# Attention and expert layer on one core: outputs scaled by GpSimd, a block passage without store waits, two shared tiles between row tiles

**Trace summary.** How to read it: one execution, slowest core, us unless ns; L and a number is a source line. 1 busy time by engine, 2 the same in 40 slices (tenths; PEclk the granted TensorE clock), 3 DMA queues, 4 the chain that set the end, 5 groups by cost and what they waited for, 6 DMA issues and landing times. The chain is left out here.

```text
span 844.4 us, 16274 instructions
## 1 busy us (share of the span) xinstructions
PE 731.9 (87%) x5776; PEld 356.6 (42%) x5776; DVE 535.2 (63%) x858; ACT 444.3 (53%) x853; POOL 441.4 (52%) x416
## 2 busy tenths in 40 slices
PE   2457999999999999999946998969999999999995
PEld 1221232222222322222214665636666666666662
DVE  8978999999999999999645575422332332333222
ACT  3534888888888888888843331202333333333321
POOL 5646998999899999998400006521222222222220
PEclk9999999999999999999987999979999999999999
DMA  7584454544445554444346115752444445444327
GB/s 249 153 240 138 131 154 137 143 136 136 129 133 139 139 153 131 149 136 122 100 137 225 50 51 215 248 178 53 87 76 92 86 76 96 81 79 98 76 39 248
DMA packets 86171, 110.55 MB, mean 131 GB/s; under 512 B 42072, under 2 KB 53912, under 8 KB 86032
## 3 DMA queue, kind: packets, MB, share of 16 engines
q1 hardware_dynamic: 67856, 59.50, 25.4%
q0 software_dynamic: 17664, 49.77, 22.0%
q10 hardware_dynamic: 576, 0.26, 0.1%
HBM read 63.60 MB, written 49.17 MB: 134 GB/s over the span
## 5 line engine op out<-in xcount | busy, mean ns | idle before, releaser
L438 DVE TENSOR_REDUCE nmax<-psM 128x2 f32<-128x1024 f32 x256 | 300.8, 1219 | 22.9 <-PE psM L324 22.7
L533 ACT ACTIVATE pr<-psS 128x512 f32<-128x512 f32 x512 | 276.2, 592 | 68.9 <-PE psS L347 66.5
L358 PE MATMUL psO<-pr,va 128*32 128x256 f32 x2048 | 164.3, 393 | 9.0 <-ACT ot L549 8.2
L851 POOL DMA_INDIRECT sum_scratch<-yo,num x39 | 60.7, 1558 | 206.1 <-ACT yo L1026 189.2
L913 PE MATMUL psH<-W,xh 128*128 (+1 forms) x440 | 137.9, 320 | 3.6 <-issue 2.2
L913 PE MATMUL psU<-W,xh 128*128 (+1 forms) x440 | 138.1, 321 | 0.0
L324 PE MATMUL psM<-ks,qs 48*128 48x512 f16 x512 | 107.6, 401 | 27.6 <-DVE ob L452 20.1
L1090 DVE SCALAR_TENSOR_TENSOR gg<-psU,gg 128x352 f32<-128x352 f32 x55 | 28.8, 524 | 145.5 <-ACT gg L1008 145.5
L1008 ACT ACTIVATE gg<-psH 128x352 f32<-128x352 f32 x55 | 25.5, 464 | 169.1 <-PE psU L913 169.1
L347 PE MATMUL psS<-qs,ks 49*128 49x512 f16 x512 | 105.8, 387 | 0.0
L939 PE MATMUL psY<-W,gh 128*128 (+1 forms) x330 | 98.3, 379 | 6.4 <-issue 2.8
(11 more groups left out here) (138 smaller groups left out, 859.6 us busy)
## 6 DMA issues: line engine op xcount, KB each, us to landing
wst<-in_L_ffn_w_dram POOLq DMA_DIRECT2D x32, 352.0 KB, 3.7
slots_in_scratch<-zrow POOLq DMA_DIRECT2D x32, 322.5 KB, 4.7
xt<-slots_in_scratch SPq DMA_DIRECT2D x39, 258.0 KB, 3.0
q_scratch<-W SPq DMA_DIRECT2D x24, 256.0 KB
qs<-q_scratch SPq DMA_DIRECT2D x64, 96.0 KB, 2.6
xr<-sum_scratch SPq DMA_DIRECT2D x19, 256.0 KB, 5.1
W<-in_x_dram SPq DMA_DIRECT2D x16, 256.0 KB, 8.3
ob<-in_x_dram SPq DMA_DIRECT2D x32, 128.0 KB, 2.9
```

The costliest lines, as they stand in the source:

```text
L358: last = nc.tensor.matmul(psO[32 * g:32 * g + 32, cols], va[:, u // UN * ST + t, k * VW:k * VW + 32], pr[:, t % 2, g, cols], start=(t == 0 ...
L438: nc.vector.tensor_reduce(to, psM[:, at % 2], AX.X, ALU.max, negate=True).then_inc(s_mfree, 1)
L533: nc.scalar.activation(pr[:, t % 2, g], psS[at % 3][:], ACT.Exp, scale=SCALE / Q_SCALE).then_inc(s_sfree, 1)
L851: nc.gpsimd.indirect_dma_start(out=sum_d, out_offset=bass.IndirectOffsetOnAxis(ap=num[:, r % 4].bitcast(U32), axis=0), in_=yo[:, (K_ROUTED ...
```

**Timings so far.**

| what | value |
|---|---|
| median of 3 runs | 845.95 us (842.56 to 846.1) |
| profiled execution | 846.13 us, span 844.4 us, mean granted clock 0.976 |
| PE busy | 731.9 us, 87% |
| DVE busy | 535.2 us, 63% |
| ACT busy | 444.3 us, 53% |
| POOL busy | 441.4 us, 52% |

**Task.**

```python
x = x + attention(layernorm(x), ctx, ctx)      # 32 query heads of 16, 8 key/value heads
xt = layernorm(x)
scores = sigmoid(xt @ gate_w.T)                # 8 experts
top_scores, top_idx = top_k(scores, 2)         # normalised, times 2.5
routed = sum over the 2 experts of  weight * (silu(xt @ w1[e]) * (xt @ w3[e])) @ w2[e]
shared = (silu(xt @ sw1) * (xt @ sw3)) @ sw2
out = x + routed + shared
```

**Change tried.** Four things are done together.

- The scaling and adding of a unit's output go to GpSimd. ScalarE copies the transposed output from PSUM to an SBUF buffer `on`, of which there is one; VectorE inverts the sums there; GpSimd multiplies by the inverse and adds. GpSimd does unit u after piece 9 + 2u of the weights, and units 27 to 31 after the last piece.
- The fills of the slot table are 16 of half a row instead of 32 of a quarter row, one after every third piece.
- The first block no longer ends with a wait for its stores (`yo`, which holds `on` and `ob`, and the store semaphores live through both blocks; the loads of the last rows wait instead). The square root of the first 12 tiles' variances is taken at the end of the first block.
- In the last block one shared tile follows every eighth row tile, so two instead of four, and 11 instead of nine early shared tiles come after the row tiles. Row tiles 0 and 1 are normalised before the statistics of the last four.

```diff
+            on = flat_yo[:, D:D + ST * G * VW].rearrange("p (t g c) -> p t g c", t=ST, g=G)
+            ob = flat_yo[:, 0:2 * ST * G * HD].rearrange("p (i t c) -> p i t c", i=2, t=ST)
...
                     store(UNITS - 1)
-                    for i in range(2):
-                        sp.wait_ge(s_store[i], 16 * (UNITS // 2))
...
-                    def normalise(u):
-                        at = m_at["out", u]
-                        dve.wait_ge(s_mready, at + 1)
-                        o = psM[:, at % 2, 0].rearrange("p (t g c) -> p t g c", t=ST, g=G)
-                        to = ob[:, u % 2].rearrange("p t (g d) -> p t g d", g=G)
-                        nc.vector.reciprocal(rec[:], o[:, :, :, HD]).then_inc(s_rec, 1)
-                        dve.wait_ge(s_rec, u + 1)
-                        nc.vector.tensor_tensor(o[:, :, :, 0:HD], o[:, :, :, 0:HD],
-                                                rec[:].unsqueeze(3).to_broadcast([P, ST, G, HD]),
-                                                ALU.mult).then_inc(s_scaled, 1)
-                        dve.wait_ge(s_scaled, u + 1)
-                        dve.wait_ge(s_x[u % 2], 16 * (u // 2 + 1))
-                        nc.vector.tensor_tensor(to, to, o[:, :, :, 0:HD], ALU.add).then_inc(s_mfree, 1)
+                    def invert_sums(u):
+                        dve.wait_ge(s_ofree, u + 1)
+                        if u:
+                            dve.wait_ge(s_scaled, u)
+                        nc.vector.reciprocal(rec[:], on[:, :, :, HD]).then_inc(s_rec, 1)
...
+                    def take_out(u):
+                        at = m_at["out", u]
+                        act.wait_ge(s_mready, at + 1)
+                        if u:
+                            act.wait_ge(s_ob, u)
+                        o = psM[:, at % 2, 0].rearrange("p (t g c) -> p t g c", t=ST, g=G)
+                        nc.scalar.activation(on, o[:, :, :, 0:VW], ACT.Copy).then_inc(s_ofree, 1)
...
                                 if u:
                                     copy_out(u - 1)
+                            if t == 2 and u:
+                                take_out(u - 1)
                     copy_out(UNITS - 1)
+                    take_out(UNITS - 1)
+                    act.wait_ge(s_mv2, PRE)
+                    nc.scalar.activation(sdev[:, 0:PRE], mv2[:, 0:PRE, 1], ACT.Sqrt, bias=eps2[:]).then_inc(s_sdev, 1)
...
+                    LEAD = 9
...
+                    def normalise(u):
+                        pool.wait_ge(s_rec, u + 1)
+                        o = on[:, :, :, 0:HD]
+                        nc.gpsimd.tensor_tensor(o, o, rec[:].unsqueeze(3).to_broadcast([P, ST, G, HD]),
+                                                ALU.mult).then_inc(s_scaled, 1)
+                        pool.wait_ge(s_scaled, u + 1)
+                        pool.wait_ge(s_x[u % 2], 16 * (u // 2 + 1))
+                        to = ob[:, u % 2].rearrange("p t (g d) -> p t g d", g=G)
+                        nc.gpsimd.tensor_tensor(to, to, o, ALU.add).then_inc(s_ob, 1)
...
                     for p in range(PIECES):
                         split(p)
                         if p + 2 < PIECES:
                             fetch(p + 2)
-                        if p % 2 == 0:
-                            fill(p // 2)
+                        if p % 3 == 0 and p // 3 < 2 * E:
+                            fill(p // 3)
+                        if p >= LEAD and (p - LEAD) % 2 == 0:
+                            normalise((p - LEAD) // 2)
+                    for u in range((PIECES - 1 - LEAD) // 2 + 1, UNITS):
+                        normalise(u)
...
-            FEED = NT // ST
+            NU = 2
+            FEED = NT // NU
...
-                    for i in range(ST):
-                        q = job_of[i]
+                    for q in range(NT):
+                        k, at = divmod(q, FEED)
                         turn_x(q + 1)
-                        logits(q, False)
-                        up(i)
-                        turn_x(q + 2)
-                        logits(q + 1, True)
-                        turn_x(q + 3)
-                        turn_g(i)
-                        logits(q + 2, True)
-                        turn_x(q + 4)
-                        logits(q + 3, True)
-                        if i < ST - 1:
-                            down(i)
+                        if at == 3:
+                            turn_g(k)
+                        logits(q, at != 0)
+                        if at == 0:
+                            up(k)
+                        if at == 5 and k < NU - 1:
+                            down(k)
...
-                    norm(1)
...
+                    norm(1)
+                    low(0)
+                    norm(2)
+                    low(1)
                     for n in range(PRE, NT):
                         stats(n)
```

More of the change, by code:

```diff
@@ L107, in xattn_ffn_kernel @@
         W2 = sb(whole, "W2", [P, E + 1, HC, 2, D], F16)
+        yo = sb(whole, "yo", [P, 2, D], F32)
+        s_store = [sem(whole, f"b_store{i}") for i in range(2)]
+        sdev = sb(whole, "sdev2", [P, NT], F32)
+        eps2 = sb(whole, "eps2", [P, 1], F32)
         mv2 = sb(whole, "mv2", [P, NT, 2], F32)
@@ L129, in xattn_ffn_kernel @@
             stage = early(1, B * NPART * BLK * S, F16).rearrange("p (b a k s) -> p b a k s", b=B, a=NPART, k=BLK)
-            identh = sb(st, "identh", [P, P], F16)
+            identh = early(0, P, F16)
             bst = sb(st, "bst", [P, 4, 6], F32)
@@ L135, in xattn_ffn_kernel @@
             warm = sb(st, "warm", [P, 1], F32)
-            sdev = sb(st, "sdev", [P, 4], F32)
+            sdev_a = sb(st, "sdev", [P, 4], F32)
             rstd = sb(st, "rstd", [P, 4], F32)
@@ L148, in xattn_ffn_kernel @@
             w_scale = sb(st, "w_scale", [P, 1], F32)
-            zrow = sb(st, "zrow", [P, 2, ROW // 4], F32)
-            ob = sb(st, "ob", [P, 2, ST, G * HD], F32)
+            zrow = sb(st, "zrow", [P, ROW // 2], F32)
+            flat_yo = yo[:].rearrange("p i d -> p (i d)")
+            on = flat_yo[:, D:D + ST * G * VW].rearrange("p (t g c) -> p t g c", t=ST, g=G)
+            ob = flat_yo[:, 0:2 * ST * G * HD].rearrange("p (i t c) -> p i t c", i=2, t=ST)
             gwf = ot[:, 0:DC * E].rearrange("p (c e) -> p c e", e=E)
@@ L171, in xattn_ffn_kernel @@
             s_x = [sem(st, f"b_x{i}") for i in range(2)]
-            s_store = [sem(st, f"b_store{i}") for i in range(2)]
             s_sready, s_sfree, s_mready, s_mfree = (sem(st, f"b_{n}") for n in ("sready", "sfree", "mready", "mfree"))
@@ L176, in xattn_ffn_kernel @@
             s_pre = [sem(st, f"b_pre{i}") for i in range(3)]
-            s_pv, s_ocopy, s_rec, s_scaled = (sem(st, f"b_{n}") for n in ("pv", "ocopy", "rec", "scaled"))
+            s_pv, s_ocopy, s_ofree, s_rec, s_scaled, s_ob = (
+                sem(st, f"b_{n}") for n in ("pv", "ocopy", "ofree", "rec", "scaled", "ob"))
             s_w = [sem(st, f"b_w{i}") for i in range(2)]
@@ L212, in xattn_ffn_kernel, with wait_bank @@
             m_item("out", UNITS - 1)
+            m_key = {at: key for key, at in m_at.items()}
+            max_at, read = {}, 0
+            for at in range(len(m_at)):
+                if m_key[at][0] == "max":
+                    read += 1
+                    max_at[m_key[at]] = read
+            def wait_bank(engine, at):
+                if at < 2:
+                    return
+                if m_key[at - 2][0] == "max":
+                    engine.wait_ge(s_mfree, max_at[m_key[at - 2]])
+                else:
+                    engine.wait_ge(s_ofree, m_key[at - 2][1] + 1)
             def rows_of(h):
@@ L264, in store @@
                         b, k = u // UN, u % UN
-                        sp.wait_ge(s_mfree, m_at["out", u] + 1)
+                        sp.wait_ge(s_ob, u + 1)
                         dst = sum_d[(b + 1) * S:(b + 2) * S, k * G * HD:(k + 1) * G * HD]
@@ L295, in _ @@
                             load_x(u)
-                        if u >= UNITS - 2:
-                            load_pre(6 * (u - UNITS + 2))
+                        if u == UNITS - 2:
+                            load_pre(0)
+                            load_pre(3)
+                        if u == UNITS - 1:
+                            load_pre(9)
                         if u:
                             store(u - 1)
-                        if u >= UNITS - 2:
-                            load_pre(6 * (u - UNITS + 2) + 3)
+                        if u == UNITS - 2:
+                            load_pre(6)
                     store(UNITS - 1)
-                    for i in range(2):
-                        sp.wait_ge(s_store[i], 16 * (UNITS // 2))
                 @block.tensor
@@ L319, in max_scores @@
                             pe.wait_ge(s_load[n], LOADS * (u // NSLOT + 1))
-                        if at >= 2:
-                            pe.wait_ge(s_mfree, at - 1)
```

(112 more changed lines are left out.)

9 lines of the change are left out of this document (3 added, 6 removed).

**After the run.** Run time went up by 4.5%.

The changed kernel takes 882.51 us (median of four runs, 881.42 to 887.48) against 845.33 us before: a ratio of 1.0447, with a 95% interval of 1.0419 to 1.0475. It is slower by 37 us; the forecast was 861 us with a range of 842 to 878. Runs of one kernel that lie more than 1.5% above its fastest are not set against another kernel.

A forecast was written before the change was run, and what follows sets the result against it. GpSimd, splitting weights without pause, was taken to bound attention: 324.6 us of pieces and fills, then 40.5 of scalings, put the last output near 473 us, plus 32. Less 17 given back, net plus 15: 861 us, range 842 to 878.

The forecast's parts named there:

- GpSimd starts late: Attention's start: unit 0, ready near 93 us, is scaled only after piece 9 ends near 127 us.
- Attention then runs at GpSimd's pace: Attention after unit 0: ScalarE's copy waits for GpSimd through one buffer; 27 scalings put unit 26 near 434.7 us.
- the allowance for gaps: GpSimd's scaling of a unit: 1.5 us, two operations of about 0.62 us plus gaps.
- The end of attention: Behind unit 26: three and a half units at 10.3 us and 2.5 us of ending, last output near 473 us.
- The ending of 2.5 us: Attention's end: 2.5 us after the last three and a half units, up to the last output.
- 17 us given back: Passage and last block: 2 us of store wait, 4 of opening and 11 around the routed tiles are won.
- 2 us from the stores' wait: Passage from first to last block: dropping the wait for the last stores wins about 2 us.
- 4 us from the opening: Last block's start: a quicker start wins about 4 of the idle 10.6 us in 440 to 460.
- 11 us from the wait for the routed tiles: Last block, 560 to 580 us: routing known two shared tiles earlier wins 5.8 us idle, about 11 with surroundings.
- Its way to the other side: Attention: GpSimd keeps up, a unit falls to 10.3 us, all given back adds, about 805 us; chance of faster 0.14.

**Why the prediction was right in direction and too small by 22 us.**

The main cause of the 37 us, shown: the scaling and adding of the attention outputs on GpSimd, which already has the splitting of the weights to do from 74 to 434 us. With those two operations back on VectorE, straight from PSUM, and all other parts of the change left in, the kernel took 844.5 us, a ratio of 0.9977 to the kernel before (0.9959 to 0.9994); with them on GpSimd it takes 882.5.

- **GpSimd starts late.** The forecast put the end of weight piece 9, counted from 0, near 127 us; behind it unit 0 would be scaled. It was scaled at 128.0 us, and ScalarE waited 26 us for it. Right. With unit 0 scaled behind piece 3 instead the kernel took 860.9 us: the late start is worth 22 us. ScalarE's extra copy of 0.40 us per unit is not what costs: in that run the first units stand 10.55 us apart with it, closer than the 11.27 us of the kernel before. Whether a second buffer for the copied output would shorten the waits was not tried.
- **Attention then runs at GpSimd's pace.** Right: from unit 0 to unit 26 GpSimd never waited for a unit's sums. The forecast had unit 26 done at 434.7 us, with 1.5 us for a scaling; it was done at 430.5 us, with 1.35. An operation sized from two longer ones of the same engine (0.62 us forecast, 0.63 and 0.68 measured) was good; the allowance for gaps was too large.
- **The end of attention.** The forecast had 36 us for three and a half units and 2.5 us for the ending, and put the last output 32 us later than before. Behind unit 26 it took 38.8 us to the last transposed output and 7.7 us from there, and the last output came 36.3 us later. The ending of 2.5 us was the mis-sized term: it was 7.7. Of these, 3.8 us go by until VectorE has taken the statistics of the summed rows, which stand ahead of the last two units in its queue, and 3.9 us are those two units, one after the other through the one buffer. Before, the same stretch held 6.2 us of waiting for the statistics and 1.1 us of one unit. The forecast compared an end that held the statistics with one that did not.
- **The step that failed: 17 us given back.** The forecast booked 17 us as won in the passage from the first block to the last and in the last block. Given back was nothing: the two together took 1.0 us more. With the scaling back on VectorE and the rest of the change kept, the kernel was 0.2% faster than before, so GpSimd's scaling did not hide the 17 us either. Taken one by one:
  - *2 us from the stores' wait.* The passage took 3.0 us instead of 2.5. Where VectorE did the scaling it took 0.8 us, so there the gain came; where GpSimd was the last engine to work, it did not. With GpSimd scaling and the wait put back the passage took 3.03 us. Why it takes 3 us from GpSimd's last addition into the next block is not shown.
  - *4 us from the opening.* 3.2 us came (6.2 instead of 9.4 to the first shared matmul), and were lost again before the routed tiles. Of the 10.6 us of idle time in 440 to 460 us that the forecast drew on, 3.2 us lie ahead of the last block.
  - *11 us from the wait for the routed tiles.* The forecast took an earlier routing to shorten this wait. That was the wrong releaser, and the largest of the three misses. The scatter was all issued 11 us earlier, measured from the block's start (101.8 instead of 112.8 us), but the load of the first routed rows stands in SyncE's queue behind the store of the last early shared tile, in both kernels. TensorE's hole before it stayed at 4 us of waiting for that load. With the two first loads put ahead of that store the wait fell to 0.96 us and the kernel from 882.5 to 875.2 us; by the profiles 5.7 us of that lie in the wait and the tiles behind it. The forecast had the idle time in a window, but not the line that ended it.
  - *What the two moved shared tiles did.* They left the row stage only 5.0 us shorter, with TensorE idle 7.6 us in it instead of 4.1 at a granted clock of 0.84 instead of 0.96, and made the stage behind it 11.3 us longer. In the row stage TensorE waits 5.8 us for VectorE and 1.9 us for ScalarE, where it was 2.3 us for VectorE.

Without the 17 us the forecast's own terms give 878 us, and with the measured end of attention 882. Its way to the other side, a GpSimd that keeps up, was put at 805 us; by its own terms, 17 us and 31 units of 0.86 us, it is 802.

That the pace is GpSimd's, and not that of SyncE's queue, in which the rows of maxima stand behind the stores that wait for GpSimd, was tested: with the row of maxima sent ahead of the store the kernel took 880.4 us, and only the place of the wait changed.

**What to carry to other kernels.**

Work moved to an engine that is off the critical path is put on the path if that engine has no slack in its order: add up what the engine has to do until the point where the moved work stands, and ask who waits behind a single buffer. A hole before a stage has a releaser; read which line ended it, and what stands ahead of that line in its own queue, before booking the hole as a gain of an earlier stage. And a VectorE operation that a busy GpSimd does not lengthen with an operand in PSUM (0.43 us here) can take several times as long (up to 3.25 us) when that operand is moved to SBUF.

**What the runs showed of the hardware that was not expected.**

A VectorE multiplication of 128 x 256 float32 with both operands in SBUF took 0.42 us beside an idle GpSimd and up to 3.25 us beside one that split weights (median 0.86), and the addition up to 3.64 us; with one operand in PSUM the multiplication took 0.43 us throughout beside the same work. Where VectorE scaled so from SBUF, the kernel took 888.0 us in its fastest run and up to 913.4; where it scaled from PSUM, 844.5. The Trainium skill, page "SBUF — State Buffer", section "SBUF: two separate sides", calls the pair of ports that the two engines share an exclusive lock that is held for a whole instruction. GpSimd's three operations of a piece follow each other closely (1.05 to 1.52 us each). Of the 64 multiplications and additions 32 were longer than 0.45 us: 26 of them by at most 1.5 us, as a wait for one such operation would make them, and six by 1.6 to 3.2 us, for which GpSimd would have to come first more than once in a row. So the trace agrees for the most part; that it is this lock was not isolated by a run of its own.

The change of blocks took 3.0 us in the five kernels in which GpSimd did the last addition, and 0.8 us in the two where VectorE did it and no store was waited for.
